# Four-block network on one core: order of sine and exponential in the pair loop, and a new form of the attention entry

## The chip, the cores and the metric

The kernel runs on one core of a Trainium2 chip. The metric is the device time of one execution in microseconds (us), as the median of the runs. One core has a matrix engine (PE, with its weight loads shown as PEld), a vector engine (DVE), an activation engine (ACT), a GpSimd engine (POOL) and a sync engine (SP) that here only issues transfers. Each works through its own instructions in order and waits on semaphores; data lies in SBUF and in eight banks of PSUM.

## The reference

Four blocks follow each other on an input of 2 batches, 1024 tokens and 256 channels. Each block normalizes its input, computes, normalizes the result and adds it:

```python
x = x + _layernorm(_L0_attn_ref(_layernorm(x, axis=-1), ...), axis=-1)
x = x + _layernorm(_L0_ffn_ref(_layernorm(x, axis=-1), ...), axis=-1)
x = x + _layernorm(_L1_attn_ref(_layernorm(x, axis=-1), ...), axis=-1)
x = x + _layernorm(_L1_ffn_ref(_layernorm(x, axis=-1), ...), axis=-1)
```

Two of them matter here. The first block is attention with 16 query heads and 4 key heads of width 16. Its entry projects q, k and v and rotates q and k by position:

```python
q = q * cos + _rotate_half(q) * sin
k = k * cos + _rotate_half(k) * sin
scale = 1.0 / jnp.sqrt(jnp.asarray(D, dtype=q.dtype))
scores = jnp.einsum('bhqd,bhkd->bhqk', q, k) * scale
```

The third block is a state-space mixer with 64 heads, 64 states and 8 channels a head. Its phase is a running sum of step sizes times a frequency, its inputs B and C are rotated by that phase, and a state is carried over the tokens:

```python
phi = jnp.cumsum(dt, axis=1)[..., None] * rope_freqs
Bh = _rope(Bh, phi)
Ch = _rope(Ch, phi)
...
h = a_t[..., None, None] * h + u_t[..., None] * b_t[:, :, None, :]
y = jnp.einsum('bhpn,bhn->bhp', h, c_t)
```

## The kernel before

The two batches run one after the other, each through all four blocks. All order is written by hand: every engine has its own list of instructions, and semaphores tie them. Two places are touched by the change.

**The attention entry** works on eight tiles of 128 tokens (`i`, `NT = 8`). For each tile PE projects q, k and v into PSUM bank 4 or 5 (L1582 to L1591). ACT copies the parts to SBUF, scaling q by a quarter (L871 to L874). DVE rotates q and k together, 20 heads of 16, and splits the result into three bf16 parts `SP1`, `SP2`, `SP3` whose sum has nearly f32 precision (L1198 to L1210). The six products of parts that the scores need are laid out by copies into `QX`: ACT copies the first part of q three times (L883), POOL makes nine small copies (L757 to L767). PE then transposes the 20 heads of a tile, 96 columns each (L1601), and ACT copies the result to `QT` and `KT` (L888 to L892). The rest of the attention begins when all eight tiles are there (first L1630).

**The pair loop** is the core of the mixer. Its 64 heads are taken as 32 pairs, one pair `n` a slot, and `k = n % 4` is the slot's place in a group of four. Slots 4 to 27 of a batch are a hardware loop over groups of four (L1966 on PE, L1096 on ACT, L1449 on DVE); the first four and the last four are written out with the same code (`slots`). What a slot does, by engine:

- PE: `outputs` of pair n-1 (L1900, L1906; needs the states of n-1), first half of `turn` (L1852, transposes of rotated B), `decay_args` (L1840, arguments of the exponential, into banks 0 and 1), second half of `turn`, `gram` (L1867), `turn_outputs` of n-1 (L1923), `chunk_sums` (L1883), and `phases` of pair n+3 (L1824 to L1827, eight matmuls, arguments of the sine, also into banks 0 and 1).
- ACT: `spread_decays` (L1024), `sines` of pair n+2 (L1018), copy of the first turn (L1032), `out_copy` (L1048), `decays` (L1040, an exponential), copy of the second turn, and in odd slots `chunk_inputs` (L1068), in even slots `token_inputs` (L1058). Sine and exponential lie in different function tables, so each slot has two table loads.
- DVE: `products` (L1396, L1397, L1400, L1403: four products of 1024 columns, two with the sines `T1`, two with `T2`), `mixing` of n-1 (L1415, then the scan over the chunks L1420 that gives the states), in odd slots `add_carried` (L1429, L1432), and `rotated_c` (L1408).
- POOL adds the two B products (L798). SP copies `T1` with its partitions swapped into `T2` (L596, `swap`) and fetches rows for the decays (L587).

Since phases and decay arguments share banks 0 and 1, PE and ACT hand them to and fro: `phases` waits for the last exponential, `decay_args` for the last sine.

## Time and profile before

| | us |
|---|---|
| median of 3 runs | 1512.39 |
| lowest and highest | 1508.68, 1512.81 |
| the profiled execution, its own time | 1517.93 |
| its span, first to last instruction | 1516.1 |
| busy: PE, DVE, ACT, POOL | 1283.3, 1081.3, 908.4, 454.1 |
| two entries, first projection to first L1630 (read from the timeline) | 46.9 and 44.9 |
| two pair loops, first L1396 to the last states (read from the timeline) | 290 each |

The profile is one execution. The page gives busy time by engine and by group of instructions; the timeline gives each instruction's start and duration, and in brackets how long its engine had been idle and what ended that. A busy engine is not always the one that sets the pace: the order of waits tells that. The time outside the span is 1.8 us.

### The profile page before, as it was taken

How to read it: one execution, taken by the hardware profiler on the slowest of the kernel's cores; microseconds unless marked ns; L12 is line 12 of the kernel's file. 1: busy time of each engine (PE TensorE's matmuls, PEld its weight loads, DVE VectorE, ACT ScalarE, POOL GpSimd, SP SyncE). 2: the span in 40 equal slices, each digit the busy share in tenths (PEclk: the TensorE clock that was granted, in tenths of full speed). 3: DMA queues.
4: the chain of work that ended last, by engine and by line, in shares of the span. 5: the costliest groups of instructions: out<-in, count | busy, mean ns of one | idle time of the engine just before them, and what ended most of it. 6: DMA issues, size and time to landing. Idle time of an engine off the chain costs nothing.

```text
span 1516.1 us, 39288 instructions
## 1 busy us (share of the span) xinstructions
PE 1283.3 (85%) x15688; PEld 772.0 (51%) x15688; DVE 1081.3 (71%) x1765; ACT 908.4 (60%) x1528; POOL 454.1 (30%) x431
## 2 busy tenths in 40 slices
PE   5688987898889999998846889888997999999995
PEld 3533332344557667776535333323454767766763
DVE  4677981435689999996566668614267999999947
ACT  3623447634578888885326244564345888888841
POOL 4799950024032222324124000002321222322221
PEclk9689999899899999999977799999997999999998
DMA  5000001210352223221010000000005323222200
GB/s 172 2 2 3 1 1 31 79 33 14 61 112 60 57 57 69 59 58 44 1 56 2 30 2 2 2 1 28 1 14 106 81 59 70 58 57 65 51 1 28
DMA packets 38352, 61.80 MB, mean 41 GB/s; under 512 B 15952, under 2 KB 25936, under 8 KB 37728
## 3 DMA queue, kind: packets, MB, share of 16 engines
q1 hardware_dynamic: 37952, 58.18, 15.9%
q8 instruction: 74, 1.21, 0.3%
q10 hardware_dynamic: 288, 2.10, 0.3%
q14 instruction: 38, 0.31, 0.1%
HBM read 19.48 MB, written 7.01 MB: 17 GB/s over the span
## 4 chain that ended last, share of the span: by engine, by line
PE 63%; DVE 13%; issue 9%; ACT 8%; POOL 3%; DVEq 2%; POOLq 1%; ACTq 1%; DMA 0%; SPq 0%
PE PS L1867 8%; DVE region L1219 5%; PE PS L1618 5%; PE PS L1852 4%; PE PS L1883 4%; PE PS L1680 4%; PE PS L1728 4%; PE PS L1740 4%; PE PS L1923 3%; PE PS L1630 3%; PE PS L1824 2%; PE PS L1660 2%; PE PS L1827 2%; ACT region L1018 2%; PE PS L1826 2%
## 5 line engine op out<-in xcount | busy, mean ns | idle before, releaser
L798 POOL TENSOR_TENSOR region<-region 128x1024 f32<-128x1024 f32 x64 | 155.4, 2428 | 465.7 <-DVE region L1403 465.7
L902 ACT ACTIVATE region<-PS 128x512 f32<-128x512 f32 x288 | 164.8, 597 | 132.8 <-PE PS L1680 91.1
L1219 DVE TENSOR_REDUCE region<-PS 128x1 f32<-128x512 f32 (+3 forms) x304 | 180.7, 651 | 74.1 <-PE PS L1633 40.8
L1630 PE MATMUL PS<-region 96*128 96x512 bf16 (+3 forms) x384 | 116.3, 355 | 27.5 <-DVE region L1219 19.5
L1867 PE MATMUL PS<-region 64*64 64x64 f32 x4096 | 137.3, 221 | 0.0
L1680 PE MATMUL PS<-region 99*128 99x512 bf16 x288 | 114.6, 419 | 23.4 <-ACT region L902 22.6
L1867 PEld LDWEIGHTS PS<-region 64*64 64x64 f32 x4096 | 128.5, 135 | 11.4 <-issue 11.4
L735 POOL TENSOR_TENSOR coef<-var,power 128x4 f32<-128x4 f32 (+2 forms) x16 | 16.2, 1011 | 340.9 <-DVEq L1136 340.9
L1852 PE MATMUL PS<-ident,region 128*128 128x128 f32 x512 | 86.3, 293 | 21.2 <-POOL region L798 12.7
L1018 ACT ACT_TABLE_LOAD x60 | 77.0, 1283 | 36.2 <-PE PS L1827 35.6
L1032 ACT COPY region<-PS 128x512 f32<-128x512 f32 x128 | 74.6, 583 | 32.3 <-PE PS L1852 32.3
L1680 PEld LDWEIGHTS PS<-region 99*128 99x128 bf16 x288 | 26.3, 100 | 130.4 <-ACT region L902 89.5
L1415 DVE TENSOR_TENSOR S<-PS,region 128x1024 f32<-128x1024 f32 x64 | 78.2, 1221 | 19.4 <-PE PS L1867 18.6
L1396 DVE SCALAR_TENSOR_TENSOR region<-region,rows 128x1024 f32<-128x1024 f32 x64 | 81.6, 1275 | 12.9 <-DMA region<-region 8.2
L1408 DVE TENSOR_TENSOR region<-region 128x1024 f32<-128x1024 f32 x64 | 89.9, 1404 | 0.0
L1852 PEld LDWEIGHTS PS<-ident,region 128*128 128x128 f32 x512 | 57.2, 145 | 58.8 <-ACT region L1032 34.0
L1618 PE MATMUL PS<-region 128*32 128x512 f32 x576 | 87.0, 672 | 0.2
L1400 DVE SCALAR_TENSOR_TENSOR region<-region,rows 128x1024 f32<-128x1024 f32 x64 | 81.6, 1275 | 0.0
L1397 DVE SCALAR_TENSOR_TENSOR region<-region,rows 128x1024 f32<-128x1024 f32 x64 | 81.6, 1275 | 0.0
L1403 DVE SCALAR_TENSOR_TENSOR region<-region,rows 128x1024 f32<-128x1024 f32 x64 | 81.6, 1275 | 0.0
L1630 PEld LDWEIGHTS PS<-region 96*128 96x128 bf16 x384 | 39.7, 105 | 78.6 <-DVE region L1219 58.1
L1040 ACT ACT_TABLE_LOAD x60 | 77.0, 1283 | 1.1
(257 smaller groups left out, 2888.9 us busy)
## 6 DMA issues: line engine op xcount, KB each, us to landing
region<-region SPq DMA_DIRECT2D x256, 128.0 KB, 2.3
region<-parts_scratch SPq DMA_DIRECT2D x18, 128.0 KB, 2.5
X<-in_L_attn_x_dram SPq DMA_DIRECT2D x2, 1024.0 KB, 5.6
region<-in_L_ffn_factors_dram SPq DMA_DIRECT2D x2, 1024.0 KB, 6.6
out_dram<-X SPq DMA_DIRECT2D x4, 512.0 KB, 2.9
parts_scratch<-region SPq DMA_DIRECT2D x2, 768.0 KB, 4.3
w_in_s<-in_L_attn_W_in_dram SPq DMA_DIRECT2D x1, 1216.0 KB, 7.7
region<-in_L_ffn_W_fc_dram SPq DMA_DIRECT2D x1, 1024.0 KB, 6.2
```

Of the source, the lines that this page charges most:

```text
L798: nc.gpsimd.tensor_tensor(PB1[:, r], PB1[:, r], PB2, ALU.add).then_inc(s_bb, 1)
L902: nc.scalar.activation(PB[:, u % (2 * G0), :], PS[:, 2 + u % 2, :], ACT.Exp).then_inc(s_p, 1)
L1018: nc.scalar.activation(T1[:, k % 2], PS[:, 0:2, :].rearrange("p k t -> p (k t)"), ACT.Sin, scale=-6.283185).then_inc(s_t1, 1)
L1219: nc.vector.reduce_max(MB[:, h:h + nh, k0 // 4], src, AX).then_inc(s_smu, 1)
L1396: nc.vector.scalar_tensor_tensor(PB1[:, k % 2], XV[:, 0], g(0), T1[:, k % 2], ALU.add, ALU.mult)
L1397: nc.vector.scalar_tensor_tensor(PB2, XV[:, 1], g(1), T2[:, k % 2], ALU.add, ALU.mult)
L1408: nc.vector.tensor_tensor(PC1[:, k % 2], PC1[:, k % 2], PC2, ALU.add).then_inc(s_bc, 1)
L1618: mm(PS[32 * g:32 * g + 32, 4, :], V[:, j, g, :], PB[:, v % (2 * G0), :], start=j == 0, stop=j == i, tile_position=(0, 32 * g), skip_group ...
L1630: last = mm(o, QT[0:SPLIT, h + q, i * P:(i + 1) * P], KT[0:SPLIT, (h + q) // HPG, k0 * P:(k0 + nk) * P], start=True, stop=not diag, skip_g ...
L1680: last = mm(o, KT[:, g, j * P:(j + 1) * P], QT[:, g * HPG:(g + 1) * HPG, i * P:(i + 1) * P], start=True, stop=j != i)
L1852: last = tr(PS[:, 4, (i % 4) * P:(i % 4 + 1) * P], PB1[:, r, i * P:(i + 1) * P], ident[:])
L1867: last = mm(PS[q, 2 + half, (i % 4) * P + 64 * c:(i % 4) * P + 64 * c + 64], PB1[q, r, t], PC1[q, r, t], start=True, stop=True, tile_posit ...
```

## The change

**Pair loop.** In even slots ACT runs the sine before the exponential, as before; in odd slots it runs the sine last, after both turn copies. So the function changes once a slot and not twice. To feed this, PE computes both sets of phases in the odd slot: those of pair n+2 between `gram` and `turn_outputs`, those of pair n+3 at the slot's end; even slots have none. `decay_args` of odd slots no longer waits for a sine. DVE's `products` takes both products with `T1` first, waiting for the sine alone, and the two with the swapped `T2` last. SP fetches the decay rows ahead of the swap in odd slots.

**Attention entry.** Two tiles are rotated at once, straight from PSUM, with cosine and sine tables that hold a factor of one half (0.5 for q times 0.5 for k replaces q's quarter). The parts go into one tensor `SP` with four places a head: first part, first part again (a copy by ACT), second, third. `QX` and all of POOL's copies go; PE transposes three windows of two neighbouring places for each head, 32 columns each, in place of one of 96. ACT copies v from two banks at once, and all 16 q heads of a tile in one copy. In the diff the removed lines of the entry are left out, since they stand in the listing above.

```diff
-QX_BANKS = ((0, 1, 2), (3, 6, 7))
+QX_BANKS = ((0, 2), (6, 3))
+Q_PARTS = (1, 0, 2)
+K_PARTS = (1, 2, 0)
...
+        RA = sb("RA", [P, 2, 20, D0])
+        RB = sb("RB", [P, 2, 20, D0])
+        SP = sb("SP", [P, 2, 2, 20, 4, D0], BF16)
+        arena.used = spare_at + 4160
         MB = sb("MB", [P, H0, 2])
         NM = sb("NM", [P, H0])
...
+                    if n % 2 == 1:
+                        decay_rows(n + 2)
                     swap(n + 2, n)
-                    decay_rows(n + 2)
+                    if n % 2 == 0:
+                        decay_rows(n + 2)
                     if n < 3:
...
+                def copy_v(t):
+                    act.wait_ge(s_rd, b * NT // 2 + t + 1)
+                    for dst, c in ((V, 320), (VW, 384)):
+                        last = nc.scalar.copy(dst[:, 2 * t:2 * t + 2, :, 0:D0],
+                                              PS[:, 4:6, c:c + 64].rearrange("p t (h d) -> p t h d", d=D0))
+                    last.then_inc(s_vv, 1)
+                def copy_parts(n):
+                    q, k = QX_BANKS[n % 2]
+                    act.wait_ge(s_qxt, b * NT + n + 1)
+                    nc.scalar.copy(QT[0:SPLIT, :, n * P:(n + 1) * P],
+                                   PS[0:SPLIT, q:q + 2, :].bitcast(BF16).rearrange("p b (h t) -> p (b h) t", h=8))
+                    nc.scalar.copy(KT[0:SPLIT, :, n * P:(n + 1) * P],
+                                   psb(k)[0:SPLIT, 0:4 * P].rearrange("p (h t) -> p h t", h=4)).then_inc(s_qt, 1)
+                for t in range(NT // 2):
+                    copy_v(t)
+                    act.wait_ge(s_sp, b * NT // 2 + t + 1)
+                    nc.scalar.copy(SP[:, t % 2, :, :, 1], SP[:, t % 2, :, :, 0]).then_inc(s_dup, 1)
+                    if t > 0:
+                        copy_parts(2 * t - 2)
+                        copy_parts(2 * t - 1)
+                copy_parts(NT - 2)
+                copy_parts(NT - 1)
                 u = 0
                 for step in plan:
                     kind, i = step[:2]
...
+                        if k % 2 == 0 and not (last and k >= 2):
                             sines(n + 2, k)
                         turn_copy(n, k, 0)
                         if not (first and k == 0):
                             out_copy(n - 1, k + 3)
                         decays(n, k)
                         turn_copy(n, k, 1)
+                        if k % 2 == 1 and not (last and k >= 2):
+                            sines(n + 2, k)
                         if k % 2 == 1 and not (last and k == 3):
                             chunk_inputs(n + 1, k + 1)
...
+                    dve.wait_ge(s_qkv, b * NT + 2 * t + 2)
+                    qk = PS[:, 4:6, 0:320].rearrange("p t (h d) -> p t h d", d=D0)
+                    bc = lambda a, x, e: a[:, 2 * t:2 * t + 2, x:e].unsqueeze(2).to_broadcast([P, 2, 20, e - x])
                     nc.vector.tensor_tensor(RA[:], qk, bc(cosq, 0, D0), ALU.mult)
+                    nc.vector.tensor_tensor(RB[:, :, :, 0:half], qk[:, :, :, half:], bc(sinq, 0, half), ALU.mult)
+                    nc.vector.tensor_tensor(RB[:, :, :, half:], qk[:, :, :, 0:half], bc(sinq, half, D0),
+                                            ALU.mult).then_inc(s_rd, 1)
                     dve.drain()
                     nc.vector.tensor_tensor(RA[:], RA[:], RB[:], ALU.add)
                     dve.drain()
+                    dve.wait_ge(s_qxt, b * NT + max(2 * t - 2, 0))
+                    nc.vector.tensor_copy(SP[:, r, :, :, 0], RA[:]).then_inc(s_sp, 1)
                     dve.drain()
+                    nc.vector.tensor_tensor(RB[:], RA[:], SP[:, r, :, :, 0], ALU.subtract)
                     dve.drain()
+                    nc.vector.tensor_copy(SP[:, r, :, :, 2], RB[:])
                     dve.drain()
+                    nc.vector.tensor_tensor(SP[:, r, :, :, 3], RB[:], SP[:, r, :, :, 2], ALU.subtract)
                     dve.drain().then_inc(s_spl, 1)
                 p = 0
                 for step in plan:
...
+                    dve.wait_ge(s_t1, at(b, n))
 
                     dve.wait_ge(s_g, at(b, n, 2))
-
-                    dve.wait_ge(s_bb, at(b, n, 1))
                     g = lambda j: rows[:, j, bass.ds(n, 1)]
                     nc.vector.scalar_tensor_tensor(PB1[:, k % 2], XV[:, 0], g(0), T1[:, k % 2], ALU.add, ALU.mult)
-                    nc.vector.scalar_tensor_tensor(PB2, XV[:, 1], g(1), T2[:, k % 2], ALU.add, ALU.mult)
 
                     dve.wait_ge(s_yt, at(b, n, 2))
                     nc.vector.scalar_tensor_tensor(PC1[:, k % 2], XV[:, 2], g(2), T1[:, k % 2], ALU.add, ALU.mult)
+                    dve.wait_ge(s_t2[k % 2], b * PAIRS * 32 + (n - k % 2) * 32 + 64)
+
+                    dve.wait_ge(s_bb, at(b, n, 1))
+                    nc.vector.scalar_tensor_tensor(PB2, XV[:, 1], g(1), T2[:, k % 2], ALU.add, ALU.mult)
 
                     dve.wait_ge(s_bc, at(b, n, 1))
                     nc.vector.scalar_tensor_tensor(PC2, XV[:, 3], g(3), T2[:, k % 2], ALU.add, ALU.mult).then_inc(s_pm, 1)
...
+                            last = mm(bank[:, 384:448], XT[:, k, i * P - 16:i * P + 112], wqkv[:, k, 320:384],
+                                      start=k == 0, stop=k == KC - 1)
+                    last.then_inc(s_qkv, 1)
+                def turn_parts(n):
+                    q, k = QX_BANKS[n % 2]
+                    pe.wait_ge(s_spl, b * NT // 2 + n // 2 + 1)
+                    pe.wait_ge(s_dup, b * NT // 2 + n // 2 + 1)
+                    pe.wait_ge(s_qt, b * NT + max(n - 1, 0))
+                    for h in range(20):
+                        to = psb(q + h // 8 if h < H0 else k)[:, (h % 8) * P:(h % 8 + 1) * P]
+                        for g, part in enumerate(Q_PARTS if h < H0 else K_PARTS):
+                            src = SP[:, n // 2 % 2, n % 2, h, part:part + 2, :].rearrange("p s d -> p (s d)")
+                            last = tr(to[32 * g:32 * g + 32, :], src, identb[:], tile_position=(0, 32 * g))
+                    last.then_inc(s_qxt, 1)
+                for t in range(NT // 2):
+                    if t > 0:
+                        pe.wait_ge(s_vv, b * NT // 2 + t)
+                    for i in (2 * t, 2 * t + 1):
+                        project_qkv(i)
+                    if t > 0:
+                        for n in (2 * t - 2, 2 * t - 1):
+                            turn_parts(n)
+                for n in (NT - 2, NT - 1):
+                    turn_parts(n)
...
+                    if k % 2 == 1:
+                        pe.wait_ge(s_de, at(b, n, 2))
+                    else:
+                        pe.wait_ge(s_t1, at(b, n, 1))
                     for half in range(2):
                         z, turns = PS[:, half, :], flat(MV[0:96, bass.ds(it, 1), half * 512:(half + 1) * 512])
...
-                    if ahead:
-                        pe.wait_ge(s_t1, at(b, n + 2))
+                    if k % 2 == 0:
+                        pe.wait_ge(s_t1, at(b, n + ahead))
                     pe.wait_ge(s_de, at(b, n, 1))
                     pe.wait_ge(s_da[k % 2], b * PAIRS * 8 + (n - k % 2) * 8 + 16)
...
                         turn(n, k, 0)
-                        decay_args(it, k, not (last_ and k >= 2))
+                        decay_args(it, k, 1 if last_ and k >= 2 else 2)
                         turn(n, k, 1)
                         gram(n, k, 0)
                         gram(n, k, 1)
+                        if k == 1:
+                            phases(it, 3)
+                        elif k == 3 and not last_:
+                            phases(it + 1, 1)
                         if not (first and k == 0):
                             turn_outputs(n - 1, k + 3)
                         chunk_sums(n, k)
                         if first and k == 1:
                             pe.wait_ge(s_mv1, (b + 1) * 3 * 16)
-                        if k == 0:
-                            phases(it, 3)
-                        elif not last_:
+                        if k % 2 == 1 and not last_:
                             phases(it + 1, k - 1)
 
...
-        ident=np.eye(P, dtype=np.float32), cos=by_tile(cos), sin=by_tile(sin), masks=masks,
+        ident=np.eye(P, dtype=np.float32), cos=by_tile(np.float32(0.5) * cos), sin=by_tile(np.float32(0.5) * sin), masks=masks,
```

**PE in the pair loop**, the two last slots ahead of the hardware loop (k = 2, then k = 3), from the products `gram` of the slot k = 3 on. Before:

```order
L1867 MATMUL PS<-region 64x64 x32
L1923 MATMUL PS<-pick,region 64x4x16 x8
L1883 MATMUL PS<-region 64x8x2 x14
L1883 MATMUL PS<-region 64x8 x2
L1824 MATMUL PS<-region 128x512
L1825 MATMUL PS<-region 128x512
L1826 MATMUL PS<-region 128x512
L1827 MATMUL PS<-region 128x512
```

The same place now:

```order
L1867 MATMUL PS<-region 64x64 x32
L1824 MATMUL PS<-region 128x512
L1825 MATMUL PS<-region 128x512
L1826 MATMUL PS<-region 128x512
L1827 MATMUL PS<-region 128x512
...
L1923 MATMUL PS<-pick,region 64x4x16 x8
L1883 MATMUL PS<-region 64x8x2 x14
L1883 MATMUL PS<-region 64x8 x2
L1824 MATMUL PS<-region 128x512
```

A set of eight phase matmuls now lies between `gram` and the chunk sums, and a second one behind them; the slot before this one (k = 2) has none, and its chunk sums are followed at once by `outputs` (L1900).

**ACT in the pair loop**, from the exponential of the slot k = 3 into the next slot. Before, where each sine and each exponential has its own load:

```order
L1040 ACT_TABLE_LOAD [waits mixing_ready]
L1040 ACTIVATE region<-PS 128x1024 [waits decay_args_ready]
L1029 REGISTER_ALU
L1032 COPY region<-PS 128x512 [waits chunk_sums_ready,b_transposed]
L1068 ISA [waits chunk_sums_ready]
```

```order
L1015 REGISTER_ALU
L1017 REGISTER_ALU [waits phases_ready]
L1018 ACT_TABLE_LOAD
L1018 ACTIVATE region<-PS 128x1024 [waits products_ready]
L1029 ISA
```

The second piece is the sine of the slots k = 0 and k = 1 of the loop: the wait for the phases stands ahead of the table load. Now, in one piece (k = 3, written out):

```order
L1020 ACTIVATE region<-PS 128x1024 [waits mixing_ready,decay_args_ready]
L1012 COPY region<-PS 128x512 [waits chunk_sums_ready,b_transposed]
L998 ACT_TABLE_LOAD [waits products_ready]
L998 ACTIVATE region<-PS 128x1024 [waits phases_ready]
L1048 COPY region<-region 64x256 [waits chunk_sums_ready]
L1048 COPY region<-region 64x256
L1004 COPY region<-region 128x16x15 [waits states_ready]
L998 ACTIVATE region<-PS 128x1024 [waits products_ready,phases_ready]
```

The exponential (L1020) and the second sine have no load, and the one load left stands ahead of the wait for the phases.

**PE in the attention entry**, tiles 2 and 0 before, tiles 3, 0 and 1 now. Before:

```order
L1582 MATMUL PS<-wqkv,XT 128x384 [waits qk_copied]
L1582 MATMUL PS<-wqkv,XT 128x384
L1591 MATMUL PS<-wqkv,XT 128x64 x2
L1601 MATMUL PS<-identb,region 96x128 [waits qx_ready,qt_ready,kx_ready,weights_loaded]
L1601 MATMUL PS<-identb,region 96x128 x19
```

Now:

```order
L1563 MATMUL PS<-wqkv,XT 128x384 x2
L1572 MATMUL PS<-wqkv,XT 128x64 x2
L1586 MATMUL PS<-identb,region 32x128 [waits qt_ready,first_parts_doubled,split_ready]
L1586 MATMUL PS<-identb,region 32x128 x59
L1586 MATMUL PS<-identb,region 32x128 [waits qt_ready,first_parts_doubled,split_ready]
```

Twenty transposes of 96 columns became sixty of 32, two tiles follow each other, and POOL's semaphore is gone from the wait.

## Rows read from the trace of the kernel before

**Rows 1.** Page: busy time with share and instructions of each engine.

```profile
PE 1283.3 (85%) x15688; PEld 772.0 (51%) x15688; DVE 1081.3 (71%) x1765; ACT 908.4 (60%) x1528; POOL 454.1 (30%) x431
```

**Rows 2.** Timeline, PE, starts of five slots: start, duration, engine, line, tiles, count.

```profile
600.54 0.70 PE L1900 MATMUL PS<-region 128*32 128x128 f32 x16
...
609.73 0.69 PE L1900 MATMUL PS<-region 128*32 128x128 f32 x16
...
618.92 0.70 PE L1900 MATMUL PS<-region 128*32 128x128 f32 x16
...
627.54 0.69 PE L1900 MATMUL PS<-region 128*32 128x128 f32 x16
...
636.15 0.69 PE L1900 MATMUL PS<-region 128*32 128x128 f32 x16
```

**Rows 3.** Timeline, slot at 609.73: sine and decay arguments.

```profile
609.90 1.28 ACT L1018 ACT_TABLE_LOAD   x1 [1.05 <-PE PS L1827]
...
611.19 1.02 ACT L1018 ACTIVATE region<-PS 128x1024 f32<-128x1024 f32 x1
...
612.38 0.60 PE L1840 MATMUL PS<-region 120*128 120x512 bf16 x2 [0.88 <-ACT region L1018]
```

**Rows 4.** Timeline, slot at 618.92: load ahead, sine, and PE's last steps.

```profile
617.19 1.28 ACT L1018 ACT_TABLE_LOAD   x1
...
619.03 1.02 ACT L1018 ACTIVATE region<-PS 128x1024 f32<-128x1024 f32 x1 [0.55 <-PE PS L1827]
...
624.01 0.73 PE L1923 MATMUL PS<-pick,region 128*64 128x64 f32 x16
...
625.71 0.39 PE L1824 MATMUL PS<-region 96*128 x1
...
625.82 0.69 DVE L1420 TENSOR_TENSOR_SCAN region<-region,PS 128x256 f32<-128x256 f32 x1 [0.37 <-PE PS L1883]
```

**Rows 5.** Timeline, the last slots of a batch: one without phases.

```profile
680.36 0.70 PE L1900 MATMUL PS<-region 128*32 128x128 f32 x16
...
686.10 1.10 PE L1883 MATMUL PS<-region 128*64 128x16 f32 x32
...
687.26 0.69 DVE L1420 TENSOR_TENSOR_SCAN region<-region,PS 128x256 f32<-128x256 f32 x1
...
688.00 0.70 PE L1900 MATMUL PS<-region 128*32 128x128 f32 x16 [0.79 <-DVE region L1420]
```

**Rows 6.** Timeline, start of the second pair loop: first sine, swap, first product.

```profile
1153.53 1.02 ACT L1018 ACTIVATE region<-PS 128x1024 f32<-128x1024 f32 x1 [0.65 <-PE PS L1827]
...
1154.58 2.44 SPq L596 DMA_DIRECT2D region<-region  x4
...
1158.92 1.28 DVE L1396 SCALAR_TENSOR_TENSOR region<-region,rows 128x1024 f32<-128x1024 f32 x1 [3.95 <-DMA region<-region]
```

**Rows 7.** Timeline, second entry: first projection, a late transposition, first score matmul.

```profile
779.76 1.56 PE L1582 MATMUL PS<-wqkv,XT 128*128 128x384 f32 x4 [0.46 <-ACT XT L825]
...
817.09 2.34 PE L1601 MATMUL PS<-identb,region 128*96 128x128 bf16 x20 [5.00 <-POOLq L768]
...
824.67 0.29 PE L1630 MATMUL PS<-region 96*128 96x128 bf16 x1 [2.52 <-ACTq L894]
```

**Rows 8.** Timeline, prices: DVE and PE in the entry, ACT's copy, two transpositions, narrow matmuls.

```profile
73.69 0.70 PE L1644 MATMUL PS<-region 96*32 96x32 bf16 x64
...
782.96 0.49 DVE L1198 TENSOR_TENSOR region<-region,cosq 128x320 f32<-128x320 f32 x1 [6.21 <-issue]
...
783.37 0.32 DVE L1199 TENSOR_TENSOR region<-region,sinq 128x160 f32<-128x160 f32 x1
...
795.58 1.51 PE L1582 MATMUL PS<-wqkv,XT 128*128 128x384 f32 x4
...
797.63 1.29 PE L1601 MATMUL PS<-identb,region 128*96 128x128 bf16 x20
...
819.46 1.01 ACT L888 COPY region<-PS 96x1024 bf16<-96x1024 bf16 x1 [1.29 <-PE PS L1601]
```

111 lines of the change are left out of this document (16 added, 95 removed).

## The prediction

> **What bounds the kernel now.** I read the page first, then the timeline of the two places that change. By the page PE is busy 85% of the span and DVE 71% [rows 1], so PE comes first, but what counts is which of them waits in the pair loop.
>
> *Pair loop.* The starts of `outputs` (L1900) mark PE's slots: 600.54, 609.73, 618.92, 627.54, 636.15 [rows 2]. So two slots take 9.19 us, two take 8.62, and the group of four 35.61, that is 17.81 for a pair of slots. PE is the engine that never rests in the short ones. In the 9.19 slot PE stands still before `decay_args` until the sine is done: ACT starts the table load only at 609.90, when the phases are there, then 1.28 for the load and 1.02 for the sine, and PE goes on at 612.38 after 0.88 idle [rows 3]. In the 8.62 slot the load is already done at 617.19 + 1.28, the sine starts at 619.03, right after the phases, and PE does not wait for it [rows 4]. The difference between the two, 0.57 us in half of the 24 slots of the hardware loop, is all that a table load costs now. DVE follows PE: its scan waits 0.37 us for the chunk sums [rows 4].
>
> What PE does while DVE scans matters too. With phases, they run from 625.71 to the next slot at 627.54 [rows 2, 4], 1.83 us, and cover the scan, which starts at 625.82 and ends at 626.51. Without phases, at the end of a batch, the chunk sums start at 686.10, the scan runs from 687.26 for 0.69, and the next slot begins at 688.00; the slot lasts 7.64 us, 0.79 of it idle for the scan [rows 5]. So a set of phases costs PE 1.83 us but the slot only 0.98, as long as it stands behind the chunk sums.
>
> *Entry.* The second batch's entry runs from 779.76 to 824.67, 44.9 us [rows 7]; the first takes 46.9. PE is far from busy: a transposition at 817.09 follows 5.00 us of waiting for POOL's copies, and the last wait of 2.52 is for ACT's copies [rows 7]. The chain of a tile goes from ACT to DVE to POOL to PE to ACT.
>
> **The change part by part.**
>
> *Loop, removed.* One of two table loads a slot goes. ACT has idle time in the loop, so of 1.28 a slot only the 0.57 in slots k = 0 and 1 was on the path. In the new order each remaining load of a sine stands ahead of the wait for the phases, as the listing of ACT's instructions shows, so the new slots are of the kind of [rows 4], with no stall: two such slots with a set each would take 2 x 8.62 = 17.24.
>
> *Loop, moved.* But the two sets of phases are no longer one a slot. The even slot has none: 7.64 [rows 5], scan exposed. The odd slot has one behind the chunk sums, 8.62, and one more between `gram` and `turn_outputs`, where it covers nothing, since DVE's scan waits for chunk sums that are late by as much: +1.83. A pair takes 7.64 + 8.62 + 1.83 = 18.09, against 17.81: **+0.28 a pair, +3.4 for the 12 pairs of a batch's hardware loop**. Can DVE or ACT be later than that? The T1 products wait for a sine that starts as the first set ends, some 4 us before DVE turns to them, and the swapped copy lands 2.4 later [rows 6], before the T2 products, which now come another 2.4 later: no wait. The second set waits for the sine of the first; between them lie `turn_outputs` and chunk sums, 624.01 to 625.71, 1.70 us [rows 4], against 1.02 for the sine and some 0.4 for the two handoffs: it fits with 0.3 to spare. The price of the extra set lies between 0.98 (fully used as cover) and 1.83 plus 0.3 for an unseen stall; I take 1.83, the row of the same eight matmuls.
>
> *Edges of the loop.* In the first four slots of a batch there are no long slots to win from; the first set moves from the slot 0 to the slot 1, about +0.8; in the last four the one set left moves ahead of the chunk sums, 1.83 - 0.98 = +0.85.
>
> *Loop start.* The first products waited for the swap: sine ends at 1154.55, product at 1158.92 after 3.95 idle [rows 6]. Now two of the four start with the sine alone, and the last two still wait to 1158.9, so the four end two products earlier: 2 x 1.2 = **-2.4 a batch**, bounds -1 (DVE still busy with `weighted`, the XV copies behind the sine) and -2.4. POOL's sum and the first turn follow at once, so it is on the path.
>
> Sum of the loop: 3.4 + 0.8 + 0.85 - 2.4 = +2.65 a batch, **+5.3 for both**; bounds +1 and +11.
>
> *Entry.* POOL's nine copies and its handoff leave the chain. What stays, in rounds of two tiles:
> - PE: projections 2.05 a tile (795.58 to 797.63), 4.1 a round; 60 transpositions of 32 columns. The trace has no such row. Twenty of 96 columns take 1.29 [rows 8], 0.06 each; with three column groups at work side by side sixty take the same 1.3, one after the other 3.6. The narrow matmuls L1644 issue 64 in 0.70 us, 0.011 each [rows 8], so issue does not forbid it. I take 1.3 a tile, ends 1.2 and 3.6.
> - DVE: a pass over 160 columns is 0.32, over 320 it is 0.49 [rows 8]; 160 more cost 0.17, so 640 take 0.83; a round is four of these, two halves of 0.49, two casts of 0.5 to 0.8 and the drains: 5.6 to 6.4.
> - ACT: 1024 columns take 1.01 [rows 8], 2048 at most twice that and about 1.85 if the fixed part comes once; with the k part some 2.25 a tile, 4.5 a round, and 0.5 + 0.7 for v and the doubled part: 5.7, and it waits about 1.5 in between.
>
> No engine is full. The round goes: DVE's three reads 1.7, ACT's v copies 0.6, PE's projections 4.1, handoffs 0.4, so 6.8; with ACT's copies in the way of the next v copy 7.3. The entry is 4.2 (first projections) + three rounds, 21.3 + last pass 5.6 + turn 1.3 + ACT's copies of two tiles 4.5, and 1.5 in which ACT is still at the tiles before = 38.4. PE runs slower after gaps (the row at 817.09 has 2.34 in place of 1.29, after 5.00 idle [rows 7, 8]), +1.9: 40.3 against 44.9, **-4.6**. The first batch's first projection is 1.8 longer before and stays so, 42.1 against 46.9, **-4.8**. Together **-9.4**; ends -14 (no slow matmuls, rounds of 6.8) and +11 (turns of 3.6, below). Everything behind the entry, POOL's setup work too, shifts with it.
>
> On narrow transpositions the Trainium skill speaks against the change (TensorEngine Tiling, Instruction Overhead): each matmul has an overhead of about 60 cycles however short. An estimate from that page is 60 x 60 cycles at 2.4 GHz = 1.5 us a tile, an entry longer by about 1 us for both batches together. The row of L1644 disagrees, with 0.011 us a matmul against the 0.025 of the page.
>
> **Sum.** -9.4 + 5.3 = -4.1. The profiled execution took 1517.93 (span 1516.1), 5.5 over the median; it becomes 1513.8. From the median of 1512.4 it is **1508.3**.
>
> **The rivals.**
>
> *Scan covered, stall gone (faster).* If the exposed scan and the extra set do not lengthen the pair, since the sines are early and DVE, no longer held by chunk sums at both slots, has 0.37 a slot to give, a pair takes 17.24: -0.57 x 12 = -6.8 a batch, -13.7, with start -4.8 and entry -9.4: 1512.4 - 27.9 = **1484.5**. For it: DVE's wait for the chunk sums is time it could give [rows 4]. Against it: [rows 5] show the gap open as soon as the phases are gone, and PE's own work is what fills 8.62. Chance 0.14. On the price of a load, the Trainium skill (ScalarE: Activation LUTs, What ACT_TABLE_LOAD costs) adds a drain of 1.38 to the 1.28; by that this case would win 1.38 more in 24 slots, 33 us. The trace disagrees: the sine starts at 611.19, the load having ended at 611.18 [rows 3].
>
> *The entry gives nothing.* If the chain over ACT and DVE was the limit, and POOL only the last in line, only the loop's cost is left: 1512.4 + 5.3 = **1517.7**. Against: the 5.00 us that PE waits for POOL [rows 7]. Chance 0.13.
>
> *Transpositions one after the other (slower).* At 3.6 a tile PE becomes the bound of the entry: 4.2 + 6.8 to the second round, then twice 7.2 for two turns and 4.1 for the projections, then 14.4 for the last four tiles, 2.4 for the copy = 50.4, +5.5 a batch, +11: 1512.4 + 5.3 + 10.9 = **1528.6**. It turns slower from about 2.7 a tile on. Chance 0.06.
>
> *The sine in the odd slot late (slower).* If its table load waits for the phases after all, as in [rows 3], the second set is late by 1.28 - 0.3 = 1.0 a pair: 32 pairs, +32, **1536** with the entry's gain. The listing speaks against it. Chance 0.04.
>
> **How the numbers follow.** The forecast, 0.63, spreads over 1502 to 1515. A measurement of this kernel can tell about 0.3%, 4.5 us: faster means under 1507.9, slower over 1516.9. The forecast sits at that edge: half of it, 0.30, counts as faster, 0.33 as same. With 0.14 from the first rival faster is 0.44. The entry rival straddles the other edge, 0.06 same and 0.07 slower; slower is 0.07 + 0.06 + 0.04 = 0.17; same 0.39. The range 1496 to 1519 takes in the forecast with its bounds, the entry rival and the near side of the first; it leaves out the two slow ones and most of the fast one, under 0.2.
>
> **What would show it.** In the trace after: L1900 starts alternating 10.4 and 7.7 us apart, 18.1 together (17.2 is the first rival, over 19 the late sine); no idle time of PE before L1840; PE idle 0.8 for the scan in odd slots only; the load of the sine ahead of the last phase matmul; first product within 1 us of the first sine. In the entry: 60 narrow transpositions in 1.3 to 1.5 us, 40 and 42 us from the first projection to the first L1627. A changed attention stage, or a clock lower in the loop than before, would make the sum wrong.

## The result and the profile after

The median went from 1514.52 us (17 runs, 1508.68 to 1520.93) to 1509.40 us (17 runs, 1501.96 to 1515.09). The ratio is 0.9961 with a 95% interval of 0.9946 to 0.9975, that is -5.9 us, between -8 and -4 (the two medians lie 5.1 apart). The forecast of 1508.3 is 1.1 us below the median measured; the change it forecast was -4.1. The profiled execution took 1509.72 us, with a span of 1507.9 (1517.93 and 1516.1 before), at a mean granted clock of 0.929 (0.927). The two profiled executions lie 8.2 us apart and the medians 5.1, since that of before was itself 3.4 over its median; a balance read from one pair of timelines is uncertain by that much.

The page's first row, to be read beside [rows 1]:

```profile
PE 1276.3 (85%) x16312; PEld 768.6 (51%) x16328; DVE 1073.9 (71%) x1701; ACT 818.5 (54%) x1400; POOL 402.0 (27%) x271
```

ACT lost 90 us of work, half its table loads among them, and POOL 52 (160 small copies). The span lost 8. Work taken from engines that do not set the pace is worth little.

**The loop**, timeline, PE, starts of three slots as in [rows 2] and [rows 5]:

```profile
605.05 0.70 PE L1900 MATMUL PS<-region 128*32 128x128 f32 x16 [0.79 <-DVE region L1402]
...
615.36 0.69 PE L1900 MATMUL PS<-region 128*32 128x128 f32 x16
...
622.99 0.70 PE L1900 MATMUL PS<-region 128*32 128x128 f32 x16 [0.79 <-DVE region L1402]
```

10.31 and 7.63 us, 17.94 for a pair of slots, against 17.81 before and 18.09 forecast. L1402 is the scan (L1420 before); it is uncovered at the end of each even slot.

**The start of the loop**, timeline of the first batch, to be read beside [rows 6] (L1375 and L1378 are the T1 products, L1382 the first of T2):

```profile
404.60 1.02 ACT L998 ACTIVATE region<-PS 128x1024 f32<-128x1024 f32 x1 [0.65 <-PE PS L1827]
405.64 2.46 SPq L595 DMA_DIRECT2D region<-region  x4
406.49 0.58 ACT L955 COPY region<-PS 128x512 f32<-128x512 f32 x1 [0.87 <-PE PS L1781]
407.11 1.28 DVE L1375 SCALAR_TENSOR_TENSOR region<-region,rows 128x1024 f32<-128x1024 f32 x1 [1.07 <-ACT region L955]
408.31 1.28 DVE L1378 SCALAR_TENSOR_TENSOR region<-region,rows 128x1024 f32<-128x1024 f32 x1
410.18 1.28 DVE L1382 SCALAR_TENSOR_TENSOR region<-region,rows 128x1024 f32<-128x1024 f32 x1 [0.59 <-DMA region<-region]
```

The T1 products run under the swap, as forecast; what they wait for now is a copy of x by ACT (L955).

**The entry**, timeline of the second batch, to be read beside [rows 7]:

```profile
778.99 2.92 PE L1563 MATMUL PS<-wqkv,XT 128*128 128x384 f32 x4 [0.46 <-ACT XT L809]
...
803.95 2.42 PE L1586 MATMUL PS<-identb,region 128*32 128x128 bf16 x120
810.31 4.57 PE L1586 MATMUL PS<-identb,region 128*32 128x128 bf16 x120 [3.95 <-ACT region L863]
816.69 0.59 ACT L863 COPY region<-PS 96x512 bf16<-96x512 bf16 x1
817.38 0.26 PE L1627 MATMUL PS<-region 96*128 96x128 bf16 x1 [2.50 <-issue]
```

From 778.99 to 817.38 it takes 38.4 us in place of 44.9; the first batch's takes 38.6 in place of 46.9. Sixty narrow transpositions take 1.21 us when the engine is busy, 2.28 after the long wait. PE's last wait of 2.50 ends with ACT's last copy (816.69 + 0.59), as the 2.52 in [rows 7].

So the entries gave 14.8 us in the profiled execution, and the span only 8.2. Most of the rest was given back in two places that the diff does not touch, and one such place gave 4.3 on top. How far ahead of before the changed kernel is, at marks read from the two timelines:

| mark | batch 1 | batch 2 |
|---|---|---|
| first score matmul (L1627; L1630 before) | 8.2 | 7.3 |
| last score matmul | 4.5 | 7.0 |
| first phases of the pair loop | 4.4 | 11.2 |
| last scan of the pair loop | 3.3 | 10.5 |
| first matmul of the output projection (L1994; L1992) | 1.1 | 8.5 |

The 4.3 us lie between the last score matmul and the first phases of the second batch. That stretch takes 168.0 to 169.0 us in after, e1, e2, e3 and e6 and 171.0 to 172.5 in before and the six other kernels of the study, so both values occur with either entry and with either loop; what decides between them was not settled.

Between the last two marks, some 2.1 us a batch are lost to TensorE's clock. Windows of 3.3 us behind the loop: busy time and count of each engine, then granted clock, DMA share, GB/s. First after, then before, each from the last `outputs` on:

```profile
701.20:704.50 3.30, 2.21 (x48) 1.92 (x48) 0.33 (x1) 1.65 (x2) 2.50 (x3) 0.85 0.02 5
704.50:707.80 3.30, 2.29 (x6) 1.12 (x4) 2.81 (x4) 0.22 (x1) 0.00 (x0) 0.50 0.00 0
707.80:711.10 3.30, 3.30 (x6) 1.27 (x6) 1.39 (x3) 0.60 (x1) 0.00 (x0) 0.61 0.00 0
```

```profile
704.50:707.80 3.30, 1.92 (x48) 1.54 (x48) 0.58 (x2) 1.69 (x2) 1.57 (x2) 1.00 0.00 0
707.80:711.10 3.30, 2.62 (x6) 1.25 (x7) 2.99 (x4) 0.78 (x2) 0.00 (x0) 1.00 0.00 0
711.10:714.40 3.30, 3.24 (x11) 1.27 (x9) 3.02 (x4) 1.82 (x5) 0.06 (x1) 1.00 0.29 67
```

The mean granted clock is 0.50 and 0.61 in the last two windows (0.50 is the lower level, 1.2 GHz), over the first matmuls of the gate, and 1.00 there before. Before, a shorter low stretch lay ahead of the last scan (704.10), in the last slot of the loop:

```profile
697.90:701.20 3.30, 3.30 (x36) 2.18 (x36) 1.03 (x1) 2.48 (x4) 3.30 (x3) 0.56 0.02 5
```

Now it lies behind the last scan (700.84). The place matters less than the 2.1 says: in before it made the last slot 8.67 and 8.65 us long, and with the low stretch gone from there the last slot takes 7.79 and 7.48, so 0.9 and 1.2 us of the loss come back.

The 3.7 us lost inside the first batch's attention go with DVE operations that run beside POOL. One line of DVE there, a cast of 16 columns, in both kernels (durations min, median, max in ns; the second row of each is the second batch's, where POOL has nothing to do):

```profile
L1247 DVE CAST region<-region x8: 174/175/877, 70.1 to 229.5; 128x16 bf16<-128x16 f32 x8
L1247 DVE CAST region<-region x8: 174/175/176, 829.6 to 979.4; 128x16 bf16<-128x16 f32 x8
```

```profile
L1228 DVE CAST region<-region x8: 174/730/2165, 61.9 to 224.6; 128x16 bf16<-128x16 f32 x8
L1228 DVE CAST region<-region x8: 174/174/175, 822.3 to 972.4; 128x16 bf16<-128x16 f32 x8
```

The same cast takes 0.17 us alone and up to 2.17 beside POOL. The longest one, timeline of after:

```profile
109.84 2.34 POOL L699 TENSOR_TENSOR region<-region 128x1024 f32<-128x1024 f32 x1
110.06 2.17 DVE L1228 CAST region<-region 128x16 bf16<-128x16 f32 x1
112.29 2.22 DVE L1230 TENSOR_TENSOR region<-region 128x16 bf16<-128x16 f32 x1
```

It ends 0.05 us after POOL's operation does, and the next small one is caught by POOL's next. Not every meeting costs that much. In the same trace a cast at 165.25 beside a POOL operation from 165.06 to 167.83 took 0.87, and two that began 0.04 us ahead of a POOL operation (137.25, 193.88) took 0.17; in before, three that began while a POOL operation was running (95.32, 140.02, 196.70) took 0.17 too. The Trainium skill (SBUF — State Buffer, SBUF: two separate sides) says that DVE and GpSimd share a pair of ports, and that a DVE operation which needs it (one in a mode of two ports, or one with two inputs in SBUF beside a GpSimd operation that reads SBUF) and a GpSimd operation shut each other out for a whole instruction, the one that starts first going ahead. The row at 110.06 and the two casts that began first agree with that rule; the 0.87 and the three casts of before do not show it.

That these meetings cost the stage its 3.7 us is argued and not shown. All operations of 128x16 in it together take 18.6 us of DVE in before and 30.9 in after, and over the twelve kernels the stage mostly grows with them, from 158.2 us (17.5 of them) to 166.1 (30.9). But the time at the lower clock inside the stage mostly grows along (33.8 us in the 158.2, 42.2 in before, 46.3 in after, 53.7 in e6 with its 163.9), and no run separates the two.

### The profile page after: what moved, and what is told of

It is laid out like the page before. It is cut to its first block, busy times and chain, and to the rows that moved or that the text cites. A ratio compares the mean times of both kernels' runs of the same rounds, so it can differ in the third digit from the quotient of the medians.

```text
span 1507.9 us, 40070 instructions
## 1 busy us (share of the span) xinstructions
PE 1276.3 (85%) x16312; PEld 768.6 (51%) x16328; DVE 1073.9 (71%) x1701; ACT 818.5 (54%) x1400; POOL 402.0 (27%) x271
## 4 chain that ended last, share of the span: by engine, by line
PE 67%; DVE 15%; ACT 9%; issue 5%; DVEq 2%; POOL 1%; DMA 1%; SPq 0%; ACTq 0%; POOLq 0%
PE PS L1867 9%; DVE region L1200 5%; PE PS L1852 5%; PE PS L1615 4%; PE PS L1883 4%; PE PS L1677 4%; PE PS L1725 4%; PE PS L1737 4%; PE PS L1900 3%; PE PS L1627 3%; PE PS L1923 3%; ACT region L1012 2%; PE PS L1824 2%; PE PS L1906 2%; PE PS L1657 2%
## 5 line engine op out<-in xcount | busy, mean ns | idle before, releaser
L1200 DVE TENSOR_REDUCE region<-PS 128x1 f32<-128x512 f32 (+3 forms) x304 | 180.6, 651 | 67.2 <-PE PS L1630 42.2
L1627 PE MATMUL PS<-region 96*128 96x512 bf16 (+3 forms) x384 | 117.5, 357 | 26.3 <-DVE region L1200 18.6
L1012 ACT COPY region<-PS 128x512 f32<-128x512 f32 x128 | 75.5, 590 | 85.1 <-PE PS L1852 85.1
L998 ACT ACTIVATE region<-PS 128x1024 f32<-128x1024 f32 x64 | 65.6, 1025 | 81.2 <-PE PS L1827 81.2
L1852 PE MATMUL PS<-ident,region 128*128 128x128 f32 x512 | 84.9, 289 | 20.3 <-ACT region L1012 15.0
L1852 PEld LDWEIGHTS PS<-ident,region 128*128 128x128 f32 x512 | 54.5, 142 | 63.6 <-ACT region L1012 46.3
L1615 PE MATMUL PS<-region 128*32 128x512 f32 x576 | 83.9, 649 | 0.3
L1378 DVE SCALAR_TENSOR_TENSOR region<-region,rows 128x1024 f32<-128x1024 f32 x64 | 82.0, 1281 | 2.9 <-PE PS L1906 1.5
L1390 DVE TENSOR_TENSOR region<-region 128x1024 f32<-128x1024 f32 x64 | 84.0, 1312 | 0.0
L1382 DVE SCALAR_TENSOR_TENSOR region<-region,rows 128x1024 f32<-128x1024 f32 x64 | 81.8, 1279 | 2.4 <-DMA region<-region 2.4
L1375 DVE SCALAR_TENSOR_TENSOR region<-region,rows 128x1024 f32<-128x1024 f32 x64 | 81.8, 1278 | 2.1 <-ACT region L955 2.1
L1627 PEld LDWEIGHTS PS<-region 96*128 96x128 bf16 x384 | 39.9, 106 | 77.5 <-DVE region L1200 56.6
L1883 PE MATMUL PS<-region 128*64 128x16 f32 (+1 forms) x2048 | 71.0, 208 | 0.1
```

What stands on the lines that cost most here:

```text
L1012: nc.scalar.copy(BT[:, k % 2, 4 * half:4 * half + 4].rearrange("p t n -> p (t n)"), PS[:, 4, :]).then_inc(s_btc, 1)
L1200: nc.vector.reduce_max(MB[:, h:h + nh, k0 // 4], src, AX).then_inc(s_smu, 1)
L1378: nc.vector.scalar_tensor_tensor(PC1[:, k % 2], XV[:, 2], g(2), T1[:, k % 2], ALU.add, ALU.mult)
L1390: nc.vector.tensor_tensor(PC1[:, k % 2], PC1[:, k % 2], PC2, ALU.add).then_inc(s_bc, 1)
L1615: mm(PS[32 * g:32 * g + 32, 4, :], V[:, j, g, :], PB[:, v % (2 * G0), :], start=j == 0, stop=j == i, tile_position=(0, 32 * g), skip_group ...
L1627: last = mm(o, QT[0:SPLIT, h + q, i * P:(i + 1) * P], KT[0:SPLIT, (h + q) // HPG, k0 * P:(k0 + nk) * P], start=True, stop=not diag, skip_g ...
```

## The experiments

The distances between scans tell the state of the loop at a glance (read from the timelines, steady slots of both batches). Each ratio is against executions of before taken beside that kernel, so it can order two kernels otherwise than their medians do; where it does, the runs do not tell which is faster:

| kernel | steady slots, us | pair | median, us | ratio to before, 95% interval |
|---|---|---|---|---|
| before | 8.61, 8.61, 9.19, 9.19 | 17.81 | 1514 to 1515 | |
| after | 9.32, 8.62 | 17.94 | 1509.40 | 0.9961, 0.9946 to 0.9975 |
| e1 entry alone | as before | 17.81 | 1502.53 | 0.9907, 0.9885 to 0.9930 |
| e2 loop alone | as after | 17.94 | 1521.96 | 1.0033, 1.0010 to 1.0055 |
| e3 table first | 8.61 | 17.22 | 1502.65 | 0.9915, 0.9888 to 0.9941 |
| e4 entry and table first | 8.61 | 17.22 | 1489.98 | 0.9822, 0.9797 to 0.9848 |
| e5 after, filled end | as after | 17.94 | 1509.03 | 0.9966, 0.9944 to 0.9988 |
| e6 after, sums first | as after | 17.94 | 1509.94 | 0.9988, 0.9969 to 1.0008 |
| e7 e4, T1 products first | 8.61 | 17.22 | 1486.54 | 0.9838, 0.9815 to 0.9861 |
| e8 e1, doubling on POOL | as before | 17.81 | 1498.99 | 0.9911, 0.9888 to 0.9933 |
| e9 e6, out copy late | 9.58, 8.13 | 17.72 | 1502.79 | 0.9918, 0.9888 to 0.9948 |
| e10 e7, filled end | 8.61 | 17.22 | 1490.54 | 0.9837, 0.9813 to 0.9861 |

### The two halves apart (e1, e2)

Edit: before with the hunks of the entry alone, and before with the hunks of the loop alone (`sines`, `phases`, `decay_args`, `slots` on PE, `products`, the swaps' order).

> The kernel before with the newer attention entry alone; its pair loop is untouched. Theory of the prediction, with the sizes that the trace of after shows: the entry takes 38.5 us in place of 44.9 to 46.9, about 15 us less over the two batches, and the whole kernel is at least 9 us faster (the sum of the prediction, -9.4) if what comes behind keeps it. Rival A: the attention stage behind the first entry gives back 3.7 us whatever the loop does (so the trace of after reads), then -11. Rival B: what comes behind gives nearly all of it back, 0 to -3, and the 5 us by which after beats before come from the loop.

> The kernel before with the changed pair loop alone (orders of sine and exponential, phases, products and swaps); its attention entry is untouched. Theory of the prediction: slower by 5.3 us (bounds +1 to +11): a pair of slots 0.1 to 0.3 us longer, the first product 7 us after the sine become 2.5 us. With the slow clock that the trace of after shows under the first matmuls of the gate (1.9 us a batch) up to +6. Rival: the loop gains (a pair of slots was 17.81 and is now shorter or equal, and the start gives 2.4 us a batch): -5 to 0, which with a weak entry would also make the measured -5.1.

Measured: the entry alone -14.1 us, the loop alone +5.0, with an interval of +1.5 to +8.3. The change is a good entry with a loop that costs. The loop's +5.0 fits the forecast's +5.3, and the rival that the loop gains falls. The product of the two ratios is 0.9940, just below the interval of the whole change (0.9946 to 0.9975); with an uncertainty of 0.003 of its own it does not contradict it. How the entry's gain and the loop's loss share the last 2 or 3 us is below what these runs can tell.

In e1's profile both entries take 38.3 us and the first attention stage loses the same 3.7 us as in after, which spoke for rival A. But e4, with the same entry and the same attention code, has 159.8 us from first to last score matmul (before 162.5, after and e1 166.1, e2 161.0, e3 160.0), and e7 and e9, with the new entry too, have 158.2. So the long stage is no property of the new entry; it falls out one way or the other, and rival A holds for after and e1 alone. What decides it was not settled.

### One table load earlier (e3, e4)

```diff
                 def sines(n, k):

+                    if k < 2:
+                        act.drain()
+                        nc.scalar.activation(early[:], onesc[:], ACT.Sin)
                     act.wait_ge(s_zm, at(b, n))
```

> The kernel before with one thing added: in slots 0 and 1 of the four in the loop's body ScalarE computes the sine of one column (128x1) of ones ahead of its wait for the phases, so that the 1.28 us table load no longer stands behind that wait. Theory: the late load is all that separates the slots of 9.19 us from those of 8.62; four slots go from 35.61 to 34.5 us, 15 slots a batch lose 0.57 each, 17 us in all: about 1497. Rival: VectorE (33.3 us busy in those 35.6) and TensorE (33.3) are so near to the bound that the next wait takes the place of this one and less than a third of it comes through: 1509 or above. The added drain and activation cost under 0.3 us of ScalarE's idle time.

e4 is e1 with this edit.

> The newer entry with the old pair loop, and the table load taken ahead of the wait as in the run before. If the two gains are independent it stands below before by their sum: theory -11 - 17 = -28 (about 1486). If the loop's gain falls to the rival of that run, -11 to -16. A result below both kernels of this case by more than 10 us would say that the alternating order was a worse cure for the table loads than moving one load.

Timeline of e3, first a slot with the edit, then the start of one that needs none (L1022 is the sine, L1844 `decay_args`, L1831 the last matmul of the phases):

```profile
604.48 1.28 ACT L1018 ACT_TABLE_LOAD   x1
...
605.77 0.20 ACT L1018 ACTIVATE early<-onesc 128x1 f32<-128x1 f32 x1
605.88 1.00 ACT L1022 ACTIVATE region<-PS 128x1024 f32<-128x1024 f32 x1
...
607.05 0.60 PE L1844 MATMUL PS<-region 120*128 120x512 bf16 x2
...
612.17 1.28 ACT L1022 ACT_TABLE_LOAD   x1
...
614.01 1.02 ACT L1022 ACTIVATE region<-PS 128x1024 f32<-128x1024 f32 x1 [0.55 <-PE PS L1831]
```

The load now lies ahead of the wait for the phases in every slot, the 0.88 us of idle PE before `decay_args` [rows 3] are gone, and all steady slots take 8.61. From the first phases to the last scan the loop is 7.7 and 7.9 us shorter in the two batches. I had counted 15 long slots a batch in the expectation; the trace of before has 12 of 9.19 us, and they give 6.9 us a batch. The last slot gives another 1.2, but that is the clock and not the load: the low stretch moved behind the last scan (window 702.3 to 705.6, mean granted clock 0.54), where the way to the output projection takes 12.5 and 12.6 us in place of 11.5. The kernel gained 12.9 us, against 13.8 for the 24 long slots: nearly all came through, and the rival falls, busy as VectorE and TensorE are. e4 adds both gains, 27 us, to 1490: 19 below after. So the alternating order saved 28 table loads a batch, of which the 12 long slots had paid 0.57 each and the rest nothing, and left idle behind, while the loads that did cost were cured by a placement. The Trainium skill (ScalarE: Activation LUTs, What ACT_TABLE_LOAD costs) gives the switch a price, 1.28 us and a drain. No drain shows here, the sine starting 0.01 us after its load [rows 3], and in the loop of before the price was 0.57 or 0, by whether the load stood behind or ahead of the wait.

### What makes a pair of slots 17.94 (e6, e9)

After leaves PE idle 0.79 us before the scan is done, once a pair. e6 puts the chunk sums ahead of `turn_outputs` in even slots, to cover it:

```diff
+                        if k % 2 == 0:
+                            chunk_sums(n, k)
                         if not (first and k == 0):
                             turn_outputs(n - 1, k + 3)
-                        chunk_sums(n, k)
+                        if k % 2 == 1:
+                            chunk_sums(n, k)
```

> The kernel after, with the chunk sums ahead of turn_outputs in the even slots (where no phases stand behind them). Theory: of the 0.72 us by which a pair of after (17.94) is longer than two slots with phases behind the sums (17.22), the cause is the scan that nothing covers, 0.79 us of idle TensorE; with turn_outputs (0.65) under it the scan starts at most 0.37 earlier (then the mixing product ahead of it on VectorE ends), so a pair takes about 17.5 to 17.6 and the kernel gains 0.35 to 0.45 times 30 pairs, 10 to 13 us. Rival: what is late is not the scan but the sine and its load behind it (a table is loaded twice a pair either way); then the pair stays at 17.9 and the gain is under 2 us.

Timeline of e6, an even slot that starts at 594.38 (L1852 is `turn`, L1012 the turn copies, L1028 the out copy, L1020 the exponential):

```profile
595.49 0.66 PE L1852 MATMUL PS<-ident,region 128*128 128x128 f32 x4
...
596.19 0.59 ACT L1012 COPY region<-PS 128x512 f32<-128x512 f32 x1 [0.59 <-PE PS L1852]
596.67 0.59 ACT L1028 COPY region<-PS 128x512 f32<-128x512 f32 x1
...
597.28 1.28 ACT L1020 ACT_TABLE_LOAD   x1
...
598.57 1.02 ACT L1020 ACTIVATE region<-PS 128x1024 f32<-128x1024 f32 x1
599.49 0.58 ACT L1012 COPY region<-PS 128x512 f32<-128x512 f32 x1
...
600.13 1.10 PE L1883 MATMUL PS<-region 128*64 128x16 f32 x32 [0.58 <-ACT region L1012]
601.08 0.71 PE L1923 MATMUL PS<-pick,region 128*64 128x64 f32 x16
602.02 0.70 PE L1900 MATMUL PS<-region 128*32 128x128 f32 x16 [0.23 <-DVE region L1402]
```

My theory fell: the pair stays 17.94 and nothing is gained. The idle time only moved. The 0.79 is now 0.23, and 0.58 stands before the chunk sums, where PE waits for ACT's second turn copy (L1012). PE was never ahead: the even slot's length is a chain through ACT, from PE's first turn (595.49) over turn copy, out copy, table load, exponential, second turn copy and chunk sums to the scan. The sine that I had put at its head is not in it: ACT stands idle for 0.59 us between the sine and the first turn copy. A table load is in it, that of the exponential, with its 1.28 us. The name beside an idle stretch is the last of a chain, not its cause.

e9 takes one link out of that chain, on top of e6:

```diff
-                        if not (first and k == 0):
+                        if k % 2 == 1:
                             out_copy(n - 1, k + 3)
                         decays(n, k)
                         turn_copy(n, k, 1)
+                        if k % 2 == 0 and not (first and k == 0):
+                            out_copy(n - 1, k + 3)
```

> The sixth run's kernel (chunk sums ahead of turn_outputs in even slots) with ScalarE's out_copy moved, in even slots, from ahead of the exponential to behind the second turn copy. The sixth run left a pair at 17.94 and showed TensorE 0.58 us idle ahead of the chunk sums, released by ScalarE's second turn copy. Theory: the length of the even slot is ScalarE's chain behind the last phases: sine, turn copy, out copy, table load, exponential, second turn copy, then sums and scan; with the 0.48 us of the out copy out of it a pair takes 17.4 to 17.5, about 0.45 times 30 pairs, 12 us less than after (near 1497). Rival: another wait stands right behind (turn_outputs now waits for the later copy, the mixing product for gram), the pair keeps 17.8 or more and the gain is under 4 us.

Timeline of e9, an even slot that starts at 608.08:

```profile
611.78 1.02 ACT L1020 ACTIVATE region<-PS 128x1024 f32<-128x1024 f32 x1
612.71 0.58 ACT L1012 COPY region<-PS 128x512 f32<-128x512 f32 x1
613.17 0.61 ACT L1028 COPY region<-PS 128x512 f32<-128x512 f32 x1
...
613.28 1.23 DVE L1399 TENSOR_TENSOR S<-PS,region 128x1024 f32<-128x1024 f32 x1 [0.15 <-PE PS L1869]
613.34 1.10 PE L1885 MATMUL PS<-region 128*64 128x16 f32 x32
613.65 1.75 ACT L1038 COPY region<-region 64x128 f32 x4
...
614.49 0.69 DVE L1404 TENSOR_TENSOR_SCAN region<-region,PS 128x256 f32<-128x256 f32 x1
...
615.50 0.70 PE L1902 MATMUL PS<-region 128*32 128x128 f32 x16 [0.50 <-DVE region L1404]
```

The even slot takes 7.42 in place of 7.63, a pair 17.72. Thirty pairs of 0.22 are 6.6 us, and the median is 6.6 below that of after; that the two agree so closely is luck, since the ratio has an interval of 9 us and the two timelines differ by 5.6 from first to last scan. The chain over ACT is the cause: with 0.48 out of it the scan starts 6.41 us into the slot in place of 6.90, all of it. The pair gets only 0.22 of that. The scan ends at 615.18, yet `outputs` starts at 615.50, though the row names the scan. `outputs` also waits for `token_inputs` (L1038), and those copies, pushed back by the late out copy, end at 615.40; in after and e6 they end 0.3 us ahead of `outputs`. So the wait that stands next is another one of ACT's, not one of those that my rival named. My theory was right on the scan and missed what stands behind it, and the pair is still 0.5 us longer than that of e3.

### The products' order and the clock at the end (e5, e7, e10)

e7 is e4 with `products` as the change has them, T1 first. e5 fills PE's waits at the end of the loop:

```diff
+                def fill(count):
+                    for _ in range(count):
+                        mm(PS[:, 0, :], whole[:, 0], ones_r, start=True, stop=True)
...
                         chunk_sums(n, k)
+                        if last_ and k > 1:
+                            pe.wait_ge(s_de, at(b, n))
+                            fill(3)
...
                 outputs(PAIRS - 1, 3)
+                fill(6)
                 turn_outputs(PAIRS - 1, 3)
+                fill(4)
```

> The fourth run's kernel (newer entry, old loop, table ahead of the wait), with the products of the sine itself (T1) ahead of those of the swapped sine (T2), as the change has them. Theory: the first product no longer waits for the swap of the first slot, 2.4 us a batch (the prediction's term), and the steady slots stay at 8.61 since VectorE's four products have the same length in either order: -4.8, about 1485. Rival: the start is given back before the first scan, because the sum of the B products needs the swapped one all the same: 0 to -2.

> The kernel after, with matmuls of 128x512 bf16 added whose result nobody reads: three behind the chunk sums of the last two slots of each batch, six ahead of the last turn_outputs, four behind it, all in stretches where TensorE waits (0.79, 1.4 and 1.0 us). Theory: the granted clock of 0.50 to 0.61 over the first 7 us of the gate in after (1.00 there in before) comes from the idle stretches at the loop's end, which the changed loop leaves a little emptier; with the filling it stays at 1.00 and from the last scan to the first L1994 matmul it takes 11.5 us again in place of 13.6: -2.1 a batch, -4 in all. Rival: the clock falls for another reason (load before it), the filling changes nothing or costs its own 0 to 1.5 us a batch.

> The seventh run's kernel (newer entry, old loop with the table ahead of the wait, products of the sine first) with the filling matmuls of the fifth run at the loop's end. Theory: the granted clock stays at 1.00 from the last slot into the gate; the last slot takes 7.5 us in both batches (8.7 in one of two where it falls there) and the way from last scan to first matmul of the output projection 11.5; -1 to -2.5 us against the seventh run, about 1485, and some 28 below before (ratio 0.981). Rival: the filling costs what it gives, 1486 to 1488.

e7: from the first phases to the first scan 24.0 and 25.2 us, against 26.0 and 25.4 in e4. The start gives 2.0 in one batch and 0.2 in the other, not 2.4 in each. The medians, 1486.54 against 1489.98, have the sign of the theory and the ratios, 0.9838 against 0.9822, the other one, so whether e7 gains over e4 is open. The slots stay at 8.61 in the mean, as said (in the second batch 8.70 and 8.52 alternate).

e5, windows behind its loop, from the second half of the last `outputs` on:

```profile
703.90:707.20 3.30, 3.30 (x38) 1.48 (x29) 0.81 (x2) 1.87 (x2) 1.33 (x2) 1.00 0.00 0
707.20:710.50 3.30, 3.26 (x9) 1.44 (x8) 2.98 (x4) 0.60 (x1) 0.00 (x0) 1.00 0.00 0
```

With the waits filled the clock stays at 1.00, and from last scan to output projection it takes 12.1 us in both batches in place of 13.7 and 13.4. The median does not show those 3 us (1509.03 against 1509.40). And the other traces speak against too firm a tie between the changed loop and the low stretch: the same way takes 11.5 us where the clock is high, 12.4 to 12.8 with a short low stretch in it and 13.4 to 13.7 with a longer one, and among kernels without filling high and low occur with either loop (e2 11.5 and 12.8, e6 11.5 and 13.7, e8 13.7 and 11.5, e9 13.7 twice, e3 12.5 and 12.6, e7 11.5 twice). Of the twenty batches without filling 17 have a low stretch near the last scan, in its slot or behind it; of the four with filling none has. So filling removes it, at a cost of 0.6. On e7 one batch had it, in the last slot (8.73 us); in e10 that slot takes 7.48 and the way behind it 12.1 in both batches, so the filling costs what it gives, as the rival said.

### The entry's bound (e8)

Edit: e1 with the doubling copy (`SP[:, t % 2, :, :, 1]` from `SP[:, t % 2, :, :, 0]`) issued by GpSimd.

> The first run's kernel (newer entry, old loop) with the doubling copy of 128x640 bf16 (0.72 us on ScalarE, once a round of two tiles) moved to GpSimd. Theory: ScalarE's 6.5 us of copies bound a round of the entry (6.0 to 7.5 us), so the entry gets 0.7 a round shorter, 2 to 4 us over both batches. Rival: the chain cast, doubling, transposes, copy bounds it, GpSimd is the slower and VectorE's next operation waits for it: 0 to +4.

The copy takes 0.72 us there too. The entries take 37.9 and 37.2 us, against 38.3 in e1, 1.5 us in all, short of the 2 to 4 of the theory. But the same entry code takes 38.4 to 40.6 us in the profiles of after, e5, e6 and e10, so 1.5 us is within what it varies by, and the ratios (0.9911, 0.9907) show no gain. Whether ACT's copies bound the round stays open.

## Why the prediction was right, point by point

- **The pair of slots.** Forecast 18.09, measured 17.94: even slot 7.64 forecast and 7.63 measured, odd slot 10.45 and 10.31. The extra set of phases costs its full 1.83 us. The 0.15 was the time that I left between the two sets (1.70 by the rows of before, 1.55 now, as the sine is done in time). It is small beside the slot but not beside the forecast, which was +0.28 a pair and is +0.13. The explanation was only half of it: the scan is uncovered, but because ACT's chain makes the sums late, which e6 and e9 showed. A load is one link of that chain, the exponential's, where I had put only the 0.57 of a late sine on the path; whether moving it would shorten the slot was not run.
- **The start.** Two products early, forecast -2.4 a batch. From first phases to first scan it is 1.7 and 1.6 less. The mechanism is right, the size 0.7 off: the first product now waits 1.07 for ACT's copy of x, which I had only in the bound, and starts 1.5 us after the first sine and not within 1. The gain is not the same everywhere: e2, with the same loop, gets 0.7 and 0.1, and the mean of all batches is 24.3 us with the new order of products and 25.6 with the old.
- **The loop's sum**, +5.3: e2 measured +5.0. In the profile of after it is +1.2 and +0.8 in the two batches from the first phases to the last scan (+2.65 forecast), and some 2.1 a batch behind it. The parts of the first: the steady slots +2.0 and +1.8 (+3.4 forecast), the first four +1.5 (+0.8), the last four -0.7 and -0.9 (+0.85), because the low clock left the last slot, and the start. The part behind the last scan was not in my sum; I named a lower clock only as what could upset it. The agreement is partly luck.
- **The entry.** The term that was mis-sized. Forecast -9.4, measured -14.1 (e1) and -14.8 in the timeline. The turn of 60 narrow transpositions, 1.3 forecast, is 1.21 to 1.30: PE's column groups work side by side, and the serial rival is dead. So is the 1.5 us a tile estimated from the 60 cycles of overhead in the Trainium skill (TensorEngine Tiling, Instruction Overhead). In the second batch the three rounds, 7.1 each by my sum, took 5.9, 6.0 and 7.5 (in the first of them DVE's reads took 1.6, the v copies 0.4 and PE's projections 3.7, where I had 1.7, 0.6 and 4.1, and ACT's copies did not stand in the way); the last part, 14.8 with the 1.9 for a slow PE, took 13.3, though the slow turn is there (4.57 for two tiles); the first projections took 5.7 instead of 4.2. That makes 38.4 for 40.3. In the first batch I kept 1.8 for a first projection that was slow in before; in after it was not (4.3), and the slow one came a round later.
- **The sum.** -4.1 forecast, -5.9 by the ratio. The entry gave 5 more than I said (the two halves alone make -9). The profile has three terms that my sum had not: 3.7 lost in the first attention stage, some 2.1 lost in each batch behind the loop, and 4.3 gained ahead of the second loop. That the total came out within 2 us is in good part luck; what was right is the sign of both parts.
- **The rivals.** *Scan covered*: in after the pair is 17.94, not 17.24, so it falls. But 17.22 is what the old order reaches once its two late loads are moved. *Entry gives nothing*: falls. *Late sine*: falls, the load stands ahead of the wait. (Its 1536 leaves out the loop's own +5.3; with it the sum is 1540.)

The prediction's own row would have led to e3: it said that 0.57 us in half of the slots was all that a load costs, and took that as a reason for a small gain from fewer loads. It was a reason to ask why the other half of the slots paid nothing.

## What to carry to other kernels

Where some repetitions of a loop body are longer than others, compare them first: the cure may be one instruction's place (here a table load behind a wait, 13 us) and no new schedule. A saved instruction is worth only what it costs on the path; 56 table loads fewer did not make the loop shorter, and gathering work of two slots into one left a gap in the other. Before an idle stretch is filled, move one thing and see whether it travels.
